# Where VectorE loads the tile numbers of a step: behind its first product, or ahead of its first wait

### Which function is being tuned?

```python
# layer 0: "diff"
h_src = h[src]
edge_feats = jnp.abs(h[dst] - h_src)
new_h = jnp.concatenate([h_src, edge_feats], axis=-1) @ W_edge.T + b_edge
seg_sum = jax.ops.segment_sum(new_h, dst, num_segments=n)
...
# layer 1, for l in range(2): "att0", "att1"
att = jnp.einsum('ehd,ehd->eh', q[dst], k[src]) / scale
att = jnp.nan_to_num(jnp.clip(att, -50.0, 50.0), nan=0.0, posinf=50.0, neginf=-50.0)
m = jax.ops.segment_max(att, dst, num_segments=n)
ex = jnp.exp(att - m[dst])
s = jax.ops.segment_sum(ex, dst, num_segments=n)
alpha = ex / (s[dst] + 1e-16)
msg = (v[src] * alpha[:, :, None]).reshape(-1, D)
aggr = jax.ops.segment_sum(msg, dst, num_segments=n)
```

### What does the change do?

DVE loads the four tile numbers of the step before at the very start of a step, ahead of its waits for the expanded rows and the gathered rows. Before, it did so behind the step's first product. The instructions and the data are the same.

```diff
                     before = (it, u - 1) if u else (it - 1, 3)
-                    first = isinstance(gi, int) and gi == 0
-                    tiles = []
+                    tiles = None
+                    if not (isinstance(gi, int) and gi == 0):
+                        tiles = step_tiles(dve, o, before[0] * 4 + before[1])
 
                     def sums(*js):
                         for j in js if tiles else ():
                             add(*before, tiles, j)
 
-                    def tiles_before():
-                        if not first:
-                            tiles.extend(step_tiles(dve, o, before[0] * 4 + before[1]))
 
                     wait(dve, s, "exp", gi + 1)
                     wait(dve, s, "gath", (it + 1) * (16 * S4), u)
...
                         V.tensor_tensor(PROD[:, :, :], rows, G[:, u, :, 0:D], ALU.subtract).then_inc(s["att"], 1)
-                        tiles_before()
                         sums(0)
...
                         V.tensor_tensor(PROD[:, :, :], rows, G[:, u, :, 0:D], ALU.mult).then_inc(s["prod"], 1)
-                        tiles_before()
                         wait(dve, s, "prod", gi + 1)
```

### What did one profiled run look like?

One profiled execution on the slowest core, in us unless ns is written; L12 is line 12 of the kernel. 1 busy time (PEld: TensorE's weight loads), 2 busy tenths in 40 slices (PEclk: granted clock), 3 DMA queues, 4 the chain that ended last, 5 costly groups with the idle time before them and its releaser, 6 DMA issues. The chain is left out here.

```text
span 6356.9 us, 124800 instructions
## 1 busy us (share of the span) xinstructions
PE 4723.2 (74%) x28909; PEld 3308.5 (52%) x28910; DVE 4512.2 (71%) x12591; ACT 2985.3 (47%) x5701; POOL 2985.1 (47%) x3015
## 2 busy tenths in 40 slices
PE   5756755888888655666666666777776689999999
PEld 2322324766667544555555555666655544444455
DVE  9989987888888567999999557888888642231131
ACT  2843832777777423767676434555555310000000
POOL 2753752777777203777777104777777210000000
PEclk9989977999999868999999878888889899999999
DMA  2000001444444403555555303555555235555569
GB/s 66 0 3 1 0 23 50 119 118 118 117 118 118 64 29 111 166 166 167 167 167 167 42 22 114 154 156 156 154 155 147 41 139 188 188 173 191 187 249 317
DMA packets 476558, 767.43 MB, mean 121 GB/s; under 512 B 127646, under 2 KB 370782, under 8 KB 476412
## 3 DMA queue, kind: packets, MB, share of 16 engines
q1 hardware_dynamic: 352812, 491.57, 23.5%
q0 software_dynamic: 121344, 273.06, 17.1%
q10 hardware_dynamic: 2256, 0.89, 0.1%
HBM read 543.10 MB, written 220.82 MB: 120 GB/s over the span
## 5 line engine op out<-in xcount | busy, mean ns | idle before, releaser
L789 POOL DMA_INDIRECT ACC<-tab_kv,STAGE x1664 | 1619.5, 973 | 1199.8 <-DMA STAGE<-LISTS 693.5
L1403 ACT ACTIVATE PS<-PS,X 128x512 f32<-128x512 f32 x1456 | 963.5, 662 | 147.2 <-PE PS L1018 82.8
L1018 PE MATMUL PS<-ITEM 128*128 128x512 f16 x1456 | 584.0, 401 | 550.7 <-ACT PS L1403 548.4
L789 POOL DMA_INDIRECT SCR<-tab_h,STAGE x832 | 796.6, 957 | 317.3 <-issue 218.2
L1947 DVE TENSOR_TENSOR ACC<-ACC,PS 128x137 f32 (+1 forms) x2288 | 746.8, 326 | 192.6 <-PE PS L1010 76.0
L988 PE MATMUL PS<-Q,SCR 128*128 x4992 | 722.0, 290 | 80.8 <-issue 73.6
L988 PEld LDWEIGHTS PS<-Q,SCR 128*128 128x128 f32 x4992 | 669.2, 201 | 203.7 <-issue 182.1
L1006 PE MATMUL PS<-SCR 128*128 128x137 f32 x3328 | 562.0, 318 | 180.7 <-DVE ACC L1947 180.7
L748 POOL DMA_INDIRECT placed<-ACC,X x464 | 497.9, 1073 | 392.6 <-DVE X L1673 241.0
L1006 PEld LDWEIGHTS PS<-SCR 128*128 128x128 f32 x3328 | 486.2, 213 | 282.9 <-DVE ACC L1947 267.5
L877 PE MATMUL PS<-Q 128*128 128x416 f16 x2304 | 457.3, 342 | 160.5 <-DVE Q L1709 159.3
(11 more groups left out here) (386 smaller groups left out, 8714.0 us busy)
## 6 DMA issues: line engine op xcount, KB each, us to landing
ACC<-adj SPq DMA_DIRECT2D x206, 896.0 KB, 4.7
adj<-X SPq DMA_DIRECT2D x936, 128.0 KB
adj<-ITEM SPq DMA_DIRECT2D x520, 128.0 KB
LISTS<-adj SPq DMA_DIRECT2D x67, 896.0 KB, 4.6
ACC<-tab_kv,STAGE POOLq DMA_INDIRECT x1664
SCR<-tab_h,STAGE POOLq DMA_INDIRECT x832
tab_kv<-SCR SPq DMA_DIRECT2D x14, 896.0 KB, 4.1
placed<-ACC,X POOLq DMA_INDIRECT x464, 2.2
```

The source lines that it names most:

```text
L789: nc.gpsimd.indirect_dma_start(G[:, q, j, 0:w], None, table, bass.IndirectOffsetOnAxis(STAGE[:, u, q * S4 + j:q * S4 + j + 1], 0))\
L1018: nc.tensor.matmul(CLASS_SUM[k % 2], OHS1[:, k % ring, :], OHD[:, k % ring, :], start=False, stop=True, skip_group_check=True).then_inc(ad ...
L1403: nc.scalar.activation(CLASS_SUM[(k + 1) % 2], CLASS_SUM[k % 2], ACT.Copy, scale=KEEP[:, bass.ds(i, 1)])\
```

### How fast was the old version?

| | |
|---|---|
| median of 3 runs | 6368.23 us (6359.09 to 6372.91) |
| profiled execution, its own time | 6359.09 us |
| its span in the profile | 6356.9 us |
| PE busy | 4723.2 us (74%) |
| DVE busy | 4512.2 us (71%) |
| ACT busy | 2985.3 us (47%) |
| POOL busy | 2985.1 us (47%) |
| DVE busy from 2700 to 3300 us (att0) | 546.86 us |
| DVE busy from 4200 to 4800 us (att1) | 525.01 us |

### What was expected?

The prediction took POOL's gathers to pace the edge passes, with DVE close behind. Terms of 27 us, about nothing and 15 us gave +27 to +42 us; leaning low, it forecast 6396 us, range 6362 to 6445 us.

### Faster or slower?

New time over old: 1.0059, so slower.

The kernel with the loads ahead of the waits takes 6404.74 us (median of 5 runs, 6401.94 to 6411.22), against 6368.28 us for the kernel before on the same chip (5 runs). The ratio is 1.0059, 95% interval 1.0045 to 1.0075: slower by 36.5 us. The profiled execution itself took 6414.39 us, with a span of 6412.1 us, so its differences from the profile before sum to some 55 us, more than the medians differ by; 46 us of them lie in the three edge passes.

What follows compares the result with a forecast made beforehand.

Steps and rivals of the forecast that it cites:

- the sum of 27 to 42 us: Three edge passes: total predicted loss, +27 to +42 us, with a lean to the low end.
- POOL sets the pace and DVE is close behind: Edge passes: POOL's four gathers set the step, 5.13 us in the first attention pass; DVE has little slack.
- The four loads cost 0.72 us, of which 0.37 us a step is bare: Each DVE step: loads cost 0.72 us as on PE, the last one-hot covers 0.35 us, 0.37 us stays bare.
- the strongest way to no change: DVE's sequencer runs ahead, loads finish during the one-hots, nothing is bare: 6366 us; no separate chance given.
- 27 us in the first attention pass: First attention pass: 0.37 us bare against 0.24 us of waiting leaves +0.13 us a step, 27 us over 208 steps.
- About nothing in the second attention pass: Second attention pass: 0.37 us bare against 0.38 us of DVE waiting leaves about nothing.
- 15 us in the diff pass: Diff pass: 0.37 us bare against 0.30 us of waiting leaves +0.07 us a step, 15 us.
- give back "some": Diff pass: an earlier start of the first addition should return part of the 15 us; no size given.

### Why was the prediction right, and where its terms were off?

**The main cause.** Loading the tile numbers ahead of the step's first wait, and not behind its first product, takes time of DVE's instruction stream that no running instruction covers. In the first attention pass that used up the slack that DVE had against POOL's gathers, so POOL came to wait for free groups of its ring of four: 33.8 us more idle time in that pass, where the whole kernel lost 36.5 us. With the change in that pass alone the kernel took 6413.58 us against 6374.08 us, the whole ratio of 1.0059; with the change in full, but the 128x128 one-hots left out in that pass (an estimated 0.43 us a step of DVE's work), it took 6374.99 us and POOL's extra waiting was 0.0 us.

**The forecast was 6396 us, slower, range 6362 to 6445; measured 6404.74 us, 36.5 us slower.** The side, the mechanism and the pass that loses most were right. That the total lay within the sum of 27 to 42 us is in part luck: the first attention pass lost some 15 us more in the trace than its term, and the diff pass none of its 15 us. Point by point:

*POOL sets the pace and DVE is close behind.* Right. With 0.945 us for an undisturbed gather and 0.305 us between two, 831 intervals give 1039 us; before, the first attention pass took 1066.7 us from first to last gather, and POOL never waited more than its usual gap. DVE's busy share there was 91% (546.86 of 600 us).

*The four loads cost 0.72 us, of which 0.37 us a step is bare, that is, covered by no running instruction.* The 0.37 us was met as a mean, but by terms of other sizes. The sequencer's records give the load itself (sequencer rows of line 480 after: ns min/median/max, first and last start, times):

```profile
L480 DVEq TENSOR_LOAD <-LISTS x624: 339/346/682, 1069.3 to 5000.7; - x156
L480 DVEq FUSED_REGOPS  x600: 53/75/93, 1089.5 to 4966.4; - x150
```

One instruction of 0.35 us fetches all four numbers, and register arithmetic of 0.08 us goes before it: about 0.5 us with what lies between, not the 0.72 us read from TensorE. There the same two took 0.46 us, and a semaphore check and the arithmetic for the next matmul filled the rest. The timeline of the changed kernel in the first attention pass shows the two ways in which it lies bare (start us, us; DVE and POOL):

```profile
2705.23 0.68 DVE L2000 TENSOR_TENSOR SCR<-ACC,SCR 128x512 f32<-128x512 f32 x1
2706.64 0.35 DVE L1955 TENSOR_SCALAR ITEM<-IOTA,X 128x512 f16<-128x512 f16 x1
2706.72 1.08 POOL L789 DMA_INDIRECT ACC<-tab_kv,STAGE  x1 [1.10 <-DVE SCR L2000]
2707.22 0.69 DVE L1985 TENSOR_TENSOR SCR<-PS,ACC 128x512 f32<-128x512 f32 x1 [0.23 <-issue]
...
2711.92 0.35 DVE L1955 TENSOR_SCALAR ITEM<-IOTA,X 128x512 f16<-128x512 f16 x1
2713.04 0.69 DVE L1985 TENSOR_TENSOR SCR<-PS,ACC 128x512 f32<-128x512 f32 x1 [0.77 <-PE PS L988]
```

From the last one-hot to the product it is 2707.22 - 2706.64 = 0.58 us inside a loop turn, where the kernel before had 0.26 us when it didn't wait, and 2713.04 - 2711.92 = 1.12 us across the turn's end. There the sequencer has to branch first and its load begins only at 2712.45, 0.18 us after the one-hot has ended; before, this distance was 0.53 us. By the medians of the pass, less 0.53 us in the first step and 0.26 us in the others, 0.58 us is bare in the first step of a turn and 0.37, 0.20 and 0.32 us in the other three, 1.47 us a turn or 0.37 us a step. The third line, POOL's wait of 1.10 us in place of the usual 0.30 us, is the cost arriving where it counts: the message product (gathered rows times their weights; with it a group of the ring is free) came too late. That product ended at 2705.91 us and the gather began 0.81 us later; it was 0.81 to 0.82 us in all 28 waits of this pass whose release is on record.

*Inside a turn part of the load is hidden, because the sequencer runs ahead of the engine.* The prediction held this as the strongest way to no change, and it is half true. In the kernel before a load began at 2708.31 us, 0.14 us ahead of the start of the product in front of it. By the Trainium skill (Perfetto Trace Analysis, DVE / Act Engine Instruction) the sequencer is free to decode the next instruction once it has pushed the last one into the wait queue; the trace agrees, with 0.14 us here. It was not enough to hide 0.5 us, and in the turn shown above it hid nothing across the branch.

*27 us in the first attention pass.* The term that was mis-sized: the pass lost 41.6 us in the profiled execution, 33.8 us of it POOL's waiting and 7.8 us longer gathers. The arithmetic, bare time less the time that DVE would else wait, holds over a turn of four steps. The slack was 4 x 28.3 / 117 = 0.97 us. With the loads bare in the first step of a turn alone (0.58 us) POOL's idle time did not grow at all, nor in the other three steps alone (0.89 us); in all four (1.47 us) it grew by 33.8 us, where the excess of 0.5 us a turn gives 26 us. What fits the slack is free, what exceeds it is paid, and then more comes along. Part of the more shows in the trace: POOL's 33.8 us are 47 waits, and none of them added less than 0.28 us. TensorE was also given half its clock (1.2 in place of 2.4 GHz) in more turns of this pass. Stretches of it, kernel before, then after (PE, PEld, DVE, ACT and POOL busy, granted clock, DMA share, GB/s):

```profile
2476.00:3550.00 1074.00, 730.85 (x4633) 564.91 (x4634) 963.53 (x2892) 735.71 (x1446) 804.29 (x822) 0.96 0.58 164
```
```profile
2476.00:3550.00 1074.00, 745.62 (x4500) 593.18 (x4500) 945.78 (x2801) 713.49 (x1402) 795.84 (x806) 0.92 0.55 160
```

The clock was 0.92 and not 0.96. Turns with a half-clock stretch took 21.66 us on average against 20.89 us without one, and there were 35 such turns in 50 and not 18. DVE then waited for TensorE's sums as well, 12.0 us from 2700 to 3300 us where it had been 0.6 us. That is correlation: no run held the clock fixed, so how much of the 41.6 us goes by way of the clock stays open (0.77 us x 17 turns = 13 us is the size that the turns suggest). The turns also suggest that it is not the main part: those at full clock throughout took 20.89 us after and 20.32 us before, 0.57 us a turn or 29 us in 51 turns. And such waits alone did not make POOL wait: with the loads ahead in the first step of a turn alone DVE waited 14.2 us for TensorE's sums in the same 600 us, at a clock of 0.93 in the pass, and POOL's idle time of the pass was that of before, 253.2 us.

*About nothing in the second attention pass.* Right: 4.6 us, all in longer gathers, and two kernels that left this pass as it was showed 5.6 and 6.8 us more than the kernel before. It builds two one-hot pairs a step and not two or three, and DVE had 0.38 us idle ahead of the product.

*15 us in the diff pass.* Wrong: 1050.3 us before and 1050.4 us after from first to last gather, and the change in the first attention pass alone gave the whole ratio. DVE was busy for only 650.80 of 800 us there and had two waits in a step, before the product and before the additions. The forecast let the second give back "some"; over 800 us the first grew by 5.1 us (47.8 to 52.9) and the second shrank by 4.7 us (79.3 to 74.6), so it gave back all.

### What carries over to other kernels?

A register load on a busy engine is best placed behind a long instruction that has just been issued. First in a loop body, behind the branch, nothing covered it here: one of 0.5 us added 0.58 us of distance there and 0.20 to 0.37 us ahead of the waits of the other steps. Where a ring of buffers lies between a pacing engine and one close behind it, price a delay by comparing its sum over a turn with the slack of the turn: with the loads moved in the first step of a turn alone it cost 4.5 us here, in the other three alone 5.8 us, and in all four 36.5 us. And read a pass from its pacing engine, by its busy and idle totals with their count: the two tell waiting (33.8 us with the loads ahead of the waits) from work that takes longer (45.6 us with the loads behind the reduction).

### What did the runs show of the hardware that was not expected?

An undisturbed indirect gather of POOL takes 0.945 us; one that begins in the first 0.55 us of a DVE instruction with two inputs in SBUF is held, and how long depends on when it begins. With the loads behind the reduction in both attention passes the kernel took 6414.6 us against 6374.08 us, though POOL waited no longer than before: 159 gathers of the second attention pass took over 1.1 us in place of 46, and the pass's gathers summed to 850.6 us in place of 805.0 us.

Over eight traces all 1907 gathers that began 0.05 to 0.55 us after the start of DVE's 128x512 f32 one-hot, with both inputs in SBUF, ended 1.50 to 1.56 us after that start, so they took up to 1.45 us. All 15 that began in the first 0.55 us of the message product, which also has two SBUF inputs, were long as well. None of 1547 that began during the product, which has one input in PSUM, took over 1.1 us, and none of 2351 during the reduction, which has one input. (Another 78 long ones began during the 128x512 f16 one-hot; 74 of them had run into the message product.) By the Trainium skill (GPSIMD Engine Reference, Specifications) GpSimd's SBUF interfaces are shared with VectorE, with contention by instructions that have two SBUF inputs; the trace agrees.

Since the gathers pace DVE, the meeting repeats at about the same place in each step, and a shift of a few tenths of a microsecond turns it on for a whole pass. In the second attention pass about as many gathers began during the one-hot before as after, 188 and 180, but their median start moved from 0.53 us to 0.20 us behind the one-hot's. With the same edit in the first attention pass alone, where fewer gathers were long than before (51 against 69), the kernel took 6371.93 us against 6374.34 us. That the shift causes the loss is read from these traces; no run moved the one-hot itself.
